# A two-layer graph network on one core: layer 0's edge pipeline five steps deep with the score last, the source table built first, register loads moved ahead of the last sums

## The chip, the cores and the metric

The kernel runs on one core of one Trainium2 chip. The metric is device time in microseconds of one execution of the whole program. The kernel before takes 4132.12 us, the median of three runs (4129.28 to 4132.3).

## What is computed

A graph of 6250 nodes with 64 features and 206250 edges sorted by destination goes through two attention layers. Cut to what matters:

```
# layer 0
s_src, s_dst = h_trans @ a1, h_trans @ a2
e     = leaky_relu((s_src[src] + s_dst[dst] + bias) * scaling, 0.2)
exp_e = exp(e - segment_max(e, dst)[dst])
h_neigh = segment_sum(h_msg[src] * (exp_e / (segment_sum(exp_e, dst)[dst] + 1e-9)), dst)
h_out = leaky_relu(x + h_neigh + (x * h_neigh) @ W2.T + b2, 0.2)
x = layernorm(x + h_out)
# layer 1
h, eh = x @ W_fc.T, edge_attr @ W_fcr.T
alpha = segment_softmax(eh, dst)               # one softmax for each of 64 columns
x = layernorm(x + relu(segment_sum(alpha * (h[src] + eh), dst) + h @ loop_W))
```

## The kernel before, in words

The edges are cut into two halves, and each half into 202 chunks of 512 edges; step k of a loop handles chunk k of both halves, 1024 edges in 8 slots of 128 (`SPC`). Edges lie on partitions. Both layers run the same kind of loop, `run_steps`: a prologue of 16 steps written out, a hardware loop of bodies of 8 steps, and the last steps written out again. Every engine has its own `step0` (layer 0) or `step1` (layer 1), and inside it stands work on several chunks: `lagged(m, u, lag)` gives chunk k = step - lag. Layer 0 runs six steps past the last chunk, layer 1 five.

GpSimd's queue holds the gathers: `gather` (L517) fetches for each slot the rows of 128 source nodes by an indirect DMA into a ring of eight chunk buffers, `zring`, with indices from the table `srcT`. In layer 0 the first eight chunks come from `x`, the others from `xtab`, a copy of x with the node's score appended. A buffer is free once the sums of its chunk are done. A few slots are fetched row by row by SyncE (`help_gather`, into `landed`) and ScalarE (`fetch_act`, into `landed_act`, eight requests a step), which takes one slot off the gathers of some chunks. The first gather needs `srcT`. At the start the source numbers come in as rows, VectorE casts them (L1035), TensorE transposes them (`rows_transposed`, L816), and VectorE copies them to `srcT` (L1056). Ahead of that transpose TensorE's queue has the product of the attention weights (L821, L822), and ahead of the copy VectorE's queue has what is made of it (L1040 to L1045). `by_step`, a table of windows by step from which each VectorE step loads its registers (`step_meta`, L372), is cleared by VectorE (L1120).

A step of layer 0 on VectorE, in order: the register load and the windows of chunk k-6 added into `acc` (L1208), the destination score of the edges of k-1 (L1240 to L1248), the score of k-2, which needs the gathered rows (L1271 to L1277, `es`), score minus maximum of k-4 (L1284, `pd`), two max scans of k-3 (L1160, L1162), and the one-hots of k-4 weighted by exp (L1301). ScalarE takes the exponentials (L587 `fac`, L675 `pe_`), spreads the score over columns (L682) and then makes its row requests (L659). TensorE has the sums of k-5 (L875), the turning of the score of k-2 (L895), the turning of the maxima of k-3 (L904), and the factor products (L850).

At a layer's end the two halves are joined: `join_products` (L857, L858) ahead of the last sums, `join_factors` (L1180 to L1187) ahead of the last windows, `join_halves` behind them with a register load (`chunk_meta`, L365), two multiplies (L1318) and the addition at the seam (L1320), from which the rest of the layer starts. In layer 1 a step of TensorE begins with the sums of k-4, behind which stands the turning of exp of k-3 (L987); ScalarE copies that out (L762), and VectorE, once the rows have landed (L1437), forms the values (L1440).

The order of each queue is written out by hand, as `step0` of VectorE shows in part:

```
                k, s4, _, s2, _ = lagged(m, u, 2)
                z8, n8 = ring(m, u, 2)
                ...
                    rows_landed(L, m, k, z8, n8)
                ...
                k, s4, _, s2, n2 = lagged(m, u, 4)
                ...
                    dve.wait_ge(s_max_turned, k + 1)
```

## Time and profile before

| | us |
|---|---|
| median of three runs | 4132.12 |
| the profiled execution, its own time | 4138.13 |
| its span, first to last instruction | 4136.2 |
| GpSimd busy | 3026.5 (73%) |
| TensorE busy | 2900.5 (70%) |
| VectorE busy | 2418.9 (58%) |
| ScalarE busy | 646.9 (16%) |
| first gather of layer 0 starts | 19.78 |
| first gather of layer 1 starts | 2092.69 |

The profiled execution took 1.9 us more than its span, and 6.0 more than the median of the runs. The mean clock that was granted to TensorE is 0.608 of full speed. Start times in the rows below are microseconds from the span's start; "idle" is the engine's own idle time ahead of the instruction, and the name behind the arrow is what ended it.

### The profile page before, as it was taken

How to read it: one execution, taken by the hardware profiler on the slowest of the kernel's cores; microseconds unless marked ns; L12 is line 12 of the kernel's file. 1: busy time of each engine (PE TensorE's matmuls, PEld its weight loads, DVE VectorE, ACT ScalarE, POOL GpSimd, SP SyncE). 2: the span in 40 equal slices, each digit the busy share in tenths (PEclk: the TensorE clock that was granted, in tenths of full speed). 3: DMA queues.
4: the chain of work that ended last, by engine and by line, in shares of the span. 5: the costliest groups of instructions: out<-in, count | busy, mean ns of one | idle time of the engine just before them, and what ended most of it. 6: DMA issues, size and time to landing. Idle time of an engine off the chain costs nothing.

```text
span 4136.2 us, 88821 instructions
## 1 busy us (share of the span) xinstructions
PE 2900.5 (70%) x15386; PEld 2619.8 (63%) x15387; DVE 2418.9 (58%) x5325; ACT 646.9 (16%) x1629; POOL 3026.5 (73%) x3205
## 2 busy tenths in 40 slices
PE   3766666666666666666778777777777777778774
PEld 3766666666666666666766666666666666666664
DVE  6765555655555555555665555555555555555556
ACT  1111111101101111100231111111111112112112
POOL 6777777777777777777357777777777777777774
PEclk7555555555555555555576777777767777666665
DMA  5211211111111121121033333333333223333321
GB/s 145 47 43 42 45 42 43 45 42 43 44 43 42 42 45 42 42 44 43 19 76 66 70 69 68 66 68 73 66 67 74 66 66 71 70 67 68 72 64 25
DMA packets 383896, 235.25 MB, mean 57 GB/s; under 512 B 299623, under 2 KB 306068, under 8 KB 382837
## 3 DMA queue, kind: packets, MB, share of 16 engines
q0 software_dynamic: 100864, 104.99, 12.7%
q10 hardware_dynamic: 250822, 108.40, 10.9%
q1 hardware_dynamic: 31406, 15.06, 1.5%
q14 instruction: 778, 6.37, 0.5%
q8 instruction: 26, 0.43, 0.0%
HBM read 222.87 MB, written 5.30 MB: 55 GB/s over the span
## 4 chain that ended last, share of the span: by engine, by line
POOL 65%; issue 22%; PE 7%; DVE 3%; DMA 2%; ACT 1%; DVEq 0%; ACTq 0%; SPq 0%
POOL zring L517 65%; DMA zring<-xtab,srcT 2%; PE ps L875 2%; PE ps L895 2%; PE ps L904 1%; PE ps L850 1%; ACT arena L682 1%; DVE arena L1455 0%; PE ps L920 0%; DMA wl<-in_L_gnn_W_att_b_dram 0%; DVE small L1340 0%; DVE ts L1271 0%; DVE ubb L1273 0%; DVE pd L1284 0%; DVE small L1325 0%
## 5 line engine op out<-in xcount | busy, mean ns | idle before, releaser
L517 POOL DMA_INDIRECT zring<-htab,srcT x1576 | 1495.0, 949 | 501.3 <-issue 480.6
L517 POOL DMA_INDIRECT zring<-xtab,srcT x1512 | 1433.3, 948 | 461.2 <-issue 442.6
L895 PE MATMUL ps<-ident,arena 128*128 128x128 f32 x1616 | 419.1, 441 | 454.4 <-ACT arena L682 454.4
L875 PE MATMUL ps<-arena,big 128*128 128x32 f32 x3232 | 554.7, 336 | 228.8 <-issue 121.2
L875 PEld LDWEIGHTS ps<-arena,big 128*128 128x128 f32 x3232 | 534.9, 259 | 264.3 <-issue 263.5
L895 PEld LDWEIGHTS ps<-ident,arena 128*128 128x128 f32 x1616 | 359.8, 328 | 481.2 <-ACT arena L682 429.4
L1208 DVE SCALAR_TENSOR_TENSOR acc<-acc,fac,ps 65x32 f32 (+1 forms) x808 | 165.4, 243 | 650.1 <-issue 597.4
L1160 DVE TENSOR_TENSOR_SCAN ps<-neg,arena,ps 128x512 f32<-128x512 bf16 x402 | 517.8, 1288 | 46.9 <-issue 22.8
L875 PE MATMUL ps<-arena,zring 128*65 128x32 f32 x3232 | 395.5, 297 | 211.4 <-issue 126.0
L875 PEld LDWEIGHTS ps<-arena,zring 128*65 128x65 f32 x3232 | 370.6, 229 | 226.9 <-issue 226.9
L1162 DVE TENSOR_TENSOR_SCAN arena<-neg,ps 128x512 f32<-128x512 bf16 x404 | 493.0, 1220 | 13.9
L850 PEld LDWEIGHTS ps<-drop,pick 128*128 128x128 f32 x1616 | 362.2, 295 | 169.9 <-issue 168.7
L1013 PE MATMUL ps<-WRd,big 128*128 128x128 f32 x1616 | 305.0, 347 | 204.9 <-DVE big L1437 204.5
L1437 DVE TENSOR_TENSOR big<-ps,zring 128x512 f32<-128x512 f32 x202 | 139.4, 690 | 446.7 <-DMA zring<-htab,srcT 446.6
L1013 PEld LDWEIGHTS ps<-WRd,big 128*128 128x128 f32 x1616 | 264.9, 248 | 212.0 <-DVE big L1437 211.6
L904 PEld LDWEIGHTS ps<-ident,arena 128*128 128x128 f32 x1616 | 361.8, 329 | 2.9 <-DVE arena L1162 0.4
L904 PE MATMUL ps<-ident,arena 128*128 128x2 f32 x1616 | 353.7, 341 | 0.2 <-DVE arena L1162 0.2
L850 PE MATMUL ps<-drop,pick 128*128 128x1 f32 x1616 | 333.3, 310 | 1.5 <-ACT fac L587 0.6
L1005 PE MATMUL ps<-big,WRd 128*128 128x512 f32 x404 | 314.7, 874 | 8.2 <-DVE big L1417 5.9
L772 ACT ACTIVATE big<-ps 128x512 f32<-128x512 f32 x202 | 120.6, 597 | 926.1 <-PE ps L1013 806.0
L587 ACT ACTIVATE fac<-ps 128x2 f32<-128x2 f32 x404 | 67.8, 168 | 876.9 <-PE ps L850 425.8
L762 ACT ACTIVATE big<-ps 128x512 f32<-128x512 f32 x202 | 120.3, 596 | 472.2 <-PE ps L987 470.5
(183 smaller groups left out, 2606.7 us busy)
## 6 DMA issues: line engine op xcount, KB each, us to landing
neg<-negd ACTq DMA_DIRECT2D x404, 128.0 KB
landed<-xtab SPq DMA_DIRECT2D x3072, 0.3 KB
landed<-htab SPq DMA_DIRECT2D x3072, 0.2 KB
big<-in_edge_attr_dram ACTq DMA_DIRECT2D x101, 256.0 KB
arena<-in_edge_attr_dram ACTq DMA_DIRECT2D x100, 256.0 KB
zring<-htab,srcT POOLq DMA_INDIRECT x1576
landed_act<-xtab ACTq DMA_DIRECT2D x1536, 0.3 KB
landed_act<-htab ACTq DMA_DIRECT2D x1536, 0.2 KB
```

What stands on the lines that cost most here:

```text
L517: g.indirect_dma_start(zz[k % NZ][0:rows_, s, 0:w], None, tab[:, :], bass.IndirectOffsetOnAxis(ap=srcT[0:rows_, k * SPC + s:k * SPC + s + ...
L772: act.activation(edT[s2], bank(0), ACT.Copy).then_inc(s_edge_out, 1)
L850: last = pe.matmul(bank(7, h, h + 1), pick[:, h, :], drop[:, s2:s2 + 1], start=True, stop=True)
L875: last = pe.matmul(bank(5 + s % 2, 0, NW)[0:rows_, :], lhs[b][:, s, 0:rows_], oh[s2][:, s, 0:NW], start=s < 2, stop=s >= SPC - 2)
L895: last = pe.matmul(bank(s2, i * P, (i + 1) * P), eb[:, i * P:(i + 1) * P], ident[:, :], start=True, stop=True)
L904: last = pe.matmul(bank(2, 2 * i, 2 * i + 2), M[s2][:, i * P:(i + 1) * P], ident[:, 0:P:D], start=True, stop=True)
L1005: pe.matmul(bank(1), WRd[:, :], edT[s2], start=True, stop=True).then_inc(s_eh_turned, 1)
L1013: last = pe.matmul(bank(2, i * P, (i + 1) * P), edT[s2][:, i * P:(i + 1) * P], WRd[:, :], start=True, stop=True)
L1160: dve.tensor_tensor_scan(forward, neg[p4][:, off:off + CH], scores, prev, ALU.add, ALU.max).then_inc(L["fwd_done"], 1)
L1162: dve.tensor_tensor_scan(M[s2][:, ::-1], neg[p4][:, off + CH:off:-1], forward[:, ::-1], -BIG, ALU.add, ALU.max).then_inc(L["max_done"], 1)
L1208: dve.scalar_tensor_tensor(win, win, fac[0:rows_, 2 * s4 + h:2 * s4 + h + 1], bank(5 + h, 0, NW)[0:rows_, :], ALU.mult, ALU.add).then_inc( ...
L1437: dve.tensor_tensor(Y, bank(2), z[z8][:, 0:SPC * D], ALU.add).then_inc(s_sum_h_eh, 1)
```

## The change

Layer 0's pipeline is one step shorter: sums at lag 4 instead of 5, windows at lag 5 instead of 6, five trailing steps. On VectorE the difference `pd` stands right behind the windows, the one-hots of k-4 ahead of the scans, and the score of k-2 last. On ScalarE the spread of the score stands behind the row requests. On TensorE the turning of the score stands last, and in layer 1 the turning of exp stands ahead of the sums. At the start, `rows_transposed(1)` stands ahead of the attention product, and the copies to `srcT` ahead of what is made of that product; `by_step` has 8 instead of 12 numbers a step and is cleared by GpSimd. At each layer's end the register loads of the last steps stand ahead of the last chunk's wait for rows (`kept`), the load for the join stands in `join_factors`, and one multiply takes both ends of the seam.

```
-STEP = 12
+STEP = 8
...
+            g.memset(by_step[:, :], 0).then_inc(s_const, 1)
...
@@ ScalarE, step0
+                load_flags(L, m, u, 0)
+                keep_act(L, m, u, b, z0, XW, L["sum_done"])
+                fetch_act(L, m, u, b, xtab, XW)
+
                 k, s4, _, _, _ = lagged(m, u, 2)
                 if live(m, k):
                     act.wait_ge(s_score, k + 1)
...
-                load_flags(L, m, u, 0)
-                keep_act(L, m, u, b, z0, XW, L["sum_done"])
-                fetch_act(L, m, u, b, xtab, XW)
...
-            run_steps(act, 6, step0, ahead=WIDE, body=WIDE)
+            run_steps(act, 5, step0, ahead=WIDE, body=WIDE)
@@ TensorE
+            rows_transposed(1)
             pe.wait_ge(s_watt, 16 * 4)
...
-            rows_transposed(1)
...
-                sums(L, m, u, 5, z0, NZ, D + 1)
-
-                k, _, _, s2, _ = lagged(m, u, 2)
-                if live(m, k):
-                    pe.wait_ge(s_score_spread, k + 1)
...
+                sums(L, m, u, 4, z0, NZ, D + 1)
...
                 fac_products(L, m, u, 3)
 
+                k, _, _, s2, _ = lagged(m, u, 2)
+                if live(m, k):
+                    pe.wait_ge(s_score_spread, k + 1)
...
@@ TensorE, step1
-                k, _, _, _, _ = lagged(m, u, 4)
-                if live(m, k):
-                    pe.wait_ge(s_values, k + 1)
-                    pe.wait_ge(s_exp_out, k + 1)
-                sums(L, m, u, 4, V, 2, P)
-
                 k, _, _, s2, _ = lagged(m, u, 3)
...
                     last.then_inc(s_exp_by_edge, 1)
+
+                k, _, _, _, _ = lagged(m, u, 4)
+                if live(m, k):
+                    pe.wait_ge(s_values, k + 1)
+                    pe.wait_ge(s_exp_out, k + 1)
+                sums(L, m, u, 4, V, 2, P)
@@ VectorE, setup: the copies to srcT move ahead of dve.wait_ge(s_vsp, 1)
+            dve.wait_ge(s_rowT, 1)
+            for h in range(2):
+                last = dve.tensor_copy(halves(srcT)[h], ps[:, h * HT:(h + 1) * HT])
+            chain(last)
+            dve.sem_inc(s_srcT, 1)
+
             dve.wait_ge(s_vsp, 1)
...
-            chain(dve.memset(by_step[:, :], 0))
-            for lag, lo, width in ((1, 0, 3), (4, 3, 1), (6, 4, 3), (3, 7, 1), (5, 8, 3)):
+            dve.wait_ge(s_const, NCONST + 1)
+            for lag, lo, width in ((1, 0, 3), (4, 3, 1), (5, 4, 3), (3, 7, 1)):
@@ VectorE, join_factors
                 dve.sem_inc(L["join_ready"], 1)
+                apart(dve)
+                seam_at["column"] = chunk_meta(dve, 0, 3)[2:]
@@ VectorE, step0
+                at_step = m * UNROLL + u
+                if isinstance(m, int) and at_step >= NCH + 2:
+                    mid, far, far_0, far_1 = kept[at_step]
+                else:
+                    apart(dve)
+                    near, near_0, near_1, mid, far, far_0, far_1 = step_meta(dve, m, u, 0, 7)
+                add_windows(L, m, u, 5, D + 1, far, (far_0, far_1))
...
                 k, s4, _, s2, _ = lagged(m, u, 2)
...
                 if live(m, k):
+                    if isinstance(k, int) and k == NCH - 1:
+                        for late_step in range(1, 4):
+                            apart(dve)
+                            kept[at_step + late_step] = step_meta(dve, m, u + late_step, 3, 7)
                     rows_landed(L, m, k, z8, n8)
...
-            run_steps(dve, 6, step0)
+            run_steps(dve, 5, step0)
@@ VectorE, join_halves
-                apart(dve)
-                at_ = chunk_meta(dve, 0, 3)[2:]
                 dve.wait_ge(L["acc_done"], NCH * SPC)
-                for h in range(2):
-                    one = acc[0:rows_, ds(at_[0] + h * SHIFT, 1)]
-                    chain(dve.tensor_scalar(one, one, join[0:rows_, 6 + h:7 + h], None, ALU.mult))
+                ends = acc[0:rows_, ds(at_[0], 2 * SHIFT)].rearrange("p (h c) -> p h c", h=2)[:, :, 0:1]
+                chain(dve.tensor_tensor(ends, ends, join[0:rows_, 6:8].unsqueeze(2), ALU.mult))
@@ VectorE, step1
+                at_step = m * UNROLL + u
+                if isinstance(m, int) and at_step >= NCH + 3:
+                    far, far_0, far_1 = kept[at_step]
+                else:
+                    apart(dve)
+                    far, far_0, far_1, mid = step_meta(dve, m, u, 4, 8)
...
+                    if isinstance(k, int) and k == NCH - 1:
+                        for after in (1, 2):
+                            apart(dve)
+                            kept[at_step + after] = step_meta(dve, m, u + after, 4, 7)
                     rows_landed(L, m, k, z8, n8)
```

Where the instructions stand now, at three places. TensorE's queue at the start of the program (`wl` holds the weights, `ident` and `arena` the identity and the rows to turn), first before:

```order
L821 MATMUL ps<-wl 128x65 [waits attention_weights_loaded,const_ready]
L822 MATMUL ps<-wl 128x65
L816 MATMUL ps<-ident,arena 128x128 [waits rows_converted]
L816 MATMUL ps<-ident,arena 128x128 x11
L816 MATMUL ps<-ident,arena 128x80
```

and in the changed kernel:

```order
L818 MATMUL ps<-ident,arena 128x128 [waits rows_converted,const_ready]
L818 MATMUL ps<-ident,arena 128x128 x11
L818 MATMUL ps<-ident,arena 128x80
L824 MATMUL ps<-wl 128x65 [waits attention_weights_loaded]
L825 MATMUL ps<-wl 128x65
```

The transposes no longer stand behind the wait for the attention weights.

VectorE's queue in layer 0, the step in which the last chunk's score (`es`) is formed, before, from the score to the next step's register load:

```order
L1271 TENSOR_TENSOR ts<-us,zring 128x8 [waits sdst_of_edges,z_loaded_10]
L1273 TENSOR_TENSOR ubb<-ts,biasT 128x8 [waits score_parts_done]
L1277 SCALAR_TENSOR_TENSOR es<-ubb 128x8 [waits exponents_ready,score_parts_done]
L1284 TENSOR_TENSOR pd<-es,ps 128x8 [waits exp_ready,maxima_turned]
L1160 SCALAR_TENSOR_TENSOR ps<-neg,arena,ps 128x512 [waits neg_loaded_00,bnd_done0,maxima_turned,scores_turned]
L1162 SCALAR_TENSOR_TENSOR arena<-neg,ps 128x512 [waits fwd_done0]
L1171 TENSOR_SCALAR drop<-arena 128x1 [waits fac_product0,max_done0]
L1173 SCALAR_TENSOR_TENSOR bndM<-arena,bnd,bndM 128x1
L1300 COMPARE_AND_BRANCH [waits exp_ready,sum_done0]
L1301 TENSOR_TENSOR arena<-ps,pe_ 128x8x32
```

and in the changed kernel, from the scans of the chunk before it:

```order
L1162 SCALAR_TENSOR_TENSOR ps<-neg,arena,ps 128x512 [waits neg_loaded_00,bnd_done0,maxima_turned,scores_turned]
L1164 SCALAR_TENSOR_TENSOR arena<-neg,ps 128x512 [waits fwd_done0]
L1173 TENSOR_SCALAR drop<-arena 128x1 [waits fac_product0,max_done0]
L1175 SCALAR_TENSOR_TENSOR bndM<-arena,bnd,bndM 128x1
L372 TENSOR_LOAD by_step x3
L1316 TENSOR_TENSOR ts<-us,zring 128x8 [waits sdst_of_edges,z_loaded_10]
L1318 TENSOR_TENSOR ubb<-ts,biasT 128x8 [waits score_parts_done]
L1322 SCALAR_TENSOR_TENSOR es<-ubb 128x8 [waits exponents_ready,score_parts_done]
L1209 COMPARE_AND_BRANCH [waits sum_done0,fac_ready0]
```

The score has moved behind the scans, three register loads stand directly ahead of it, and none stands between it and the next step's windows.

TensorE's queue in layer 1, the step of the last chunk's exp, before (`arena,big` are the one-hots and the values, `ident,big` the turning of exp):

```order
L365 TENSOR_LOAD meta [waits acc_done1,onehot_ready1,values_ready,exp_by_edge_out]
L872 COMPARE_AND_BRANCH
L875 MATMUL ps<-arena,big 128x32 x8
L872 UNCONDITIONAL_BRANCH
L880 MATMUL ps<-arena,big 128x128 x8
L878 UNCONDITIONAL_BRANCH
L987 MATMUL ps<-ident,big 128x128 [waits values_ready,exp_by_edge_out,exp_turned]
L987 MATMUL ps<-ident,big 128x128 x3
```

and in the changed kernel:

```order
L983 MATMUL ps<-ident,big 128x128 [waits values_ready,exp_by_edge_out,exp_turned]
L983 MATMUL ps<-ident,big 128x128 x3
L365 TENSOR_LOAD meta [waits acc_done1,onehot_ready1,values_ready,exp_by_edge_out]
L874 COMPARE_AND_BRANCH
L877 MATMUL ps<-arena,big 128x32 x8
L874 UNCONDITIONAL_BRANCH
L882 MATMUL ps<-arena,big 128x128 x8
L880 UNCONDITIONAL_BRANCH
```

The turning of exp has changed places with the sums of the chunk before it.

## Rows read from the trace of the kernel before

**Rows 1.** The page, part 4: the chain of waits by engine.
```profile
POOL 65%; issue 22%; PE 7%; DVE 3%; DMA 2%; ACT 1%; DVEq 0%; ACTq 0%; SPq 0%
```

**Rows 2.** Groups by line (busy us, mean ns | idle us before): the gathers behind the first 64.
```profile
L517 POOL DMA_INDIRECT zring<-xtab,srcT x1512 | 1433.3, 948 | 461.2 <-issue 442.6 <-PE ps L875 18.6
```

**Rows 3.** The chain before the first gather: start us, us, what.
```profile
2.66 10.73 DMA wl<-in_L_gnn_W_att_b_dram
...
14.61 2.90 PE ps L816 x13
...
17.53 1.92 DVE srcT L1056 x2
...
19.78 1.14 POOL zring L517
```

**Rows 4.** Busy time by stretch, the first 20 us: each engine, granted clock, DMA share, GB/s.
```profile
0.00:20.00 20.00, 5.03 (x23) 4.44 (x24) 5.90 (x13) 4.20 (x4) 4.22 (x28) 1.00 0.93 194
```

**Rows 5.** Timeline of the setup: start us, us, engine, line, out<-in [idle <-releaser].
```profile
1.03 1.45 POOL L495 MEMSET arena<- 128x1617 int32 x1
...
6.53 1.03 DVE L1035 CAST arena<-hh 128x1664 f32<-128x1664 int32 x1 [3.93 <-DMA hh<-in_src_dram]
```

**Rows 6.** Timeline: the sums of chunk 0, and the first gather of chunk 8.
```profile
92.92 1.95 PE L875 MATMUL ps<-arena,zring 128*65 128x32 f32 x16
...
104.25 0.94 POOL L517 DMA_INDIRECT zring<-xtab,srcT  x1 [0.30 <-issue]
```

**Rows 7.** Timeline: a VectorE product and a gather beside it.
```profile
111.74 0.68 DVE L1266 TENSOR_TENSOR arena<-zring,vsd 128x512 f32<-128x512 f32 x1
111.78 1.45 POOL L517 DMA_INDIRECT zring<-xtab,srcT  x1 [0.30 <-issue]
```

**Rows 8.** Timeline of layer 0's loop: steps not held up, then one that waits for rows.
```profile
201.35 0.17 DVE L1271 TENSOR_TENSOR ts<-us,zring 128x8 f32<-128x8 f32 x1
...
209.47 0.16 DVE L1271 TENSOR_TENSOR ts<-us,zring 128x8 f32<-128x8 f32 x1
...
293.55 0.18 DVE L1271 TENSOR_TENSOR ts<-us,zring 128x8 f32<-128x8 f32 x1 [1.86 <-DMA zring<-xtab,srcT]
...
294.59 0.63 ACT L682 ACTIVATE arena<-es 128x512 f32<-128x512 f32 x1
...
295.27 2.08 PE L895 MATMUL ps<-ident,arena 128*128 128x128 f32 x8 [3.04 <-ACT arena L682]
...
297.07 3.10 ACTq L659 DMA_DIRECT2D landed_act<-xtab  x8
```

**Rows 9.** The chain at the end of layer 0's edge loop.
```profile
1992.51 2.28 DMA zring<-xtab,srcT
...
2008.10 1.23 DVE arena L1162
...
2012.34 1.96 PE ps L875 x16
...
2015.72 1.97 PE ps L875 x16
...
2018.78 0.75 DVEq L365
...
2020.28 1.10 DVE acc L1320
```

**Rows 10.** The chain at the end of layer 1's edge loop.
```profile
4065.61 0.97 DVEq L372
...
4068.14 3.61 PE ps L875 x16
...
4073.32 0.70 DVE big L1440
...
4075.81 3.63 PE ps L875 x16
```

**Rows 11.** Timeline: VectorE at the last landing of layer 1.
```profile
4069.75 0.69 DVE L1437 TENSOR_TENSOR big<-ps,zring 128x512 f32<-128x512 f32 x1 [1.84 <-DMA zring<-htab,srcT]
```

More of the change, by code:

```diff
@@ L907, in step0 @@
                 fac_products(L, m, u, 3)
+                k, _, _, s2, _ = lagged(m, u, 2)
+                if live(m, k):
+                    pe.wait_ge(s_score_spread, k + 1)
+                    if late(m, k - 1):
+                        pe.wait_ge(L["max_done"], k - 1)
+                    for i in range(TPC):
+                        last = pe.matmul(bank(s2, i * P, (i + 1) * P), eb[:, i * P:(i + 1) * P], ident[:, :], start=True, stop=True)
+                    last.then_inc(s_score_turned, 1)
             pe.wait_ge(s_tab, 1)
-            run_steps(pe, 6, step0)
+            run_steps(pe, 5, step0)
             L = layers[0]
@@ L1048, in _ @@
             metas = meta[:, :].rearrange("p (k n) -> p k n", n=META)
-            def halves(t):
-                return [t.rearrange("p (t h) -> p h t", h=2)[:, h, :] for h in range(2)]
-            dve.wait_ge(s_rowT, 1)
-            for h in range(2):
-                last = dve.tensor_copy(halves(srcT)[h], ps[:, h * HT:(h + 1) * HT])
-            chain(last)
-            dve.sem_inc(s_srcT, 1)
             dve.wait_ge(s_xp, 48)
@@ L1447, in _ @@
             chain = Chain(dve, L["dve_epi"])
-            join_halves(L, P, chain)
+            join_halves(L, P, chain, seam_at["column"])
             for t in range(NG + 2):
```

71 lines of the change are left out of this document (32 added, 39 removed).

## The prediction

> **What bounds the kernel.** I read the page's chain of waits first, then the groups by line, then the chain and the timeline at the four seams: before the first gather, at the end of each edge layer, and in one period of the loop between. The chain is the gather on GpSimd for 65% of the span (4136.2 us, in the table above), and most of the 22% "issue" is the gap between two gathers [rows 1]. The gathers of layer 0 behind the first 64 took 948 ns each, with 461.2 us of idle time over 1512 of them, 0.305 us each [rows 2]: one every 1.25 us, almost never waiting for anybody. Each edge loop is 1576 such gathers (in layer 0 1512 and the first 64). So an edit inside the loop is worth nothing unless it makes the step longer than a chunk's gathers (8 x 1.25 = 10.0 us, for some chunks 7 x 1.25 = 8.8 us). What can pay is what lies before the first gather, and between the last landing of a layer and the end of its `join_halves`. That is where the parts of this change are priced.
>
> **Source rows turned first.** Now the attention weights land at 13.39 (2.66 + 10.73), two products and then the 13 transposes follow from 14.61, the copies to `srcT` from 17.53 to 19.45, and the first gather starts at 19.78 [rows 3]. But the cast that feeds the transposes ended at 7.56 (6.53 + 1.03) [rows 5]. With the transposes ahead of the attention product on TensorE and the copies ahead of `vsd` on VectorE, the row is: 7.56, a hand-over between engines (at most the 0.33 us between 19.45 and 19.78; I take 0.2), 2.9 transposes, 1.9 copies, 0.33 hand-over: first gather at 12.9 to 13.0 instead of 19.78, **6.8 us earlier**. The granted clock of those first 20 us was 1.00, 2.4 GHz [rows 4]; at 1.2 GHz the transposes would cost 2.9 more and the gain would be 3.9, my lower end. The upper end is 7.0. On GpSimd the clearing of `by_step` is now ahead of the gathers: 1664 numbers on one partition, priced by the 1617-wide clearing of 1.45 us at 1.03 [rows 5]. As the last memset of that queue it ends near 6.5, long before 12.9, so it is free; were it not covered it would cost those 1.45 us. Everything behind the gathers in the queue moves with them, since each waits only for the one ahead of it.
>
> Is the ring free early enough? The ninth chunk's first gather starts at 104.25 and needs the sums of chunk 0, which ended at 94.87 [rows 6]: 9.4 us in hand. The gathers come 6.8 sooner, the sums come one step sooner in the pipeline (a step there is 8 to 9 us) and VectorE's setup loses its 3 us wait and the clearing. So the margin grows. Cost: nothing.
>
> A gather is not always 0.94 long: the one at 111.78 took 1.45 beside a VectorE product whose two inputs both lie in SBUF, started at 111.74 [rows 7]. Three short copies of the setup (`iota`, `pick`) now fall beside gathers. Bounds: 0, and 3 x 0.5 = 1.5 us; I take 0.3, as they are short. The Trainium skill, SBUF — State Buffer, "Who interferes with whom", says that a VectorE instruction with two SBUF inputs, or a copy in a two-port mode, keeps GpSimd off the shared ports for its whole length. The trace agrees for the product. By that rule the copies cost at most their own length, about 0.6 us, and the sum would be -11.9 rather than -12.2.
>
> **First layer, inside the loop.** The step on VectorE keeps its instructions; only their order changes. Left unforced it takes 8.1 us (201.35 to 209.47 from one score to the next), and in steady running it waits 1.86 us for the chunk's rows [rows 8]. The score now stands last, so the step ends with that wait. Who is late next? The spread of the score on ScalarE (0.63) and the four turning products (2.08) [rows 8] give the scans their input 2.9 us after the score; ahead of the scans VectorE now has the register load, the windows, the exponents' difference, the comparison and its products, and the one-hots: about 4.7 us. 1.8 us in hand. On ScalarE the spread is now queued behind the eight row requests, which end at 300.17 in the loop, 5.5 us after `pe_` is done and the spread begins at 294.59 to 294.64 [rows 8]. `pe_` now comes some 2.5 us into the step, so the requests end near 8.0, the score not before 8.1 (9.75 on average): no delay. Cost per step: nothing, covered by the 10 us of gathers.
>
> **First layer, the end.** Count from the landing of chunk 200 (1992.51 + 2.28 = 1994.79) [rows 9]. Before: the scans of chunk 201 end at 2009.33 (14.5), the sums of chunk 200 run from 2012.34, those of 201 from 2015.72, and the seam's addition ends at 2021.38 (26.6). After:
> - score of 200 at 0.7, spread and turned by 3.5, its scans and their two small followers (1.3 + 1.2 + 0.4) to 6.4;
> - then the three register loads, of four numbers each, that now stand ahead of the last score. A load of four took 0.97 [rows 10], with its gaps 1.05: to 9.6. This is a cost, 3.2 us, on the path;
> - score of 201 at 10.2, spread and turned 13.0, scans to 15.6: 1.1 **later** than before;
> - from there on the old path was 12.05 long. The sums of 200 (1.96 between 2012.34 and the last pair of products) have already run: 1.8 less. The load ahead of the join (0.75 and some 0.5 around it) has run in the shadow of the last sums: 1.2 less. One multiply instead of two: 0.3 less. 12.05 - 3.3 = 8.8.
> The end is at 24.4 instead of 26.6: **2.2 us**. Bounds: if the three loads overlap like one, 2 more (4.2); if each costs 1.5 and the scans find their scores late, 2 less (0.2).
>
> **Second layer.** In the loop TensorE now turns exp(k-3) before the sums of k-4. Both finish inside the 10 us of gathers: nothing. At the end it counts: the last rows land just before 4069.75, where VectorE had waited 1.84 for them [rows 11], but the last values wait until 4073.32, because the turning of exp stood behind 3.61 us of sums that began at 4068.14 [rows 10]. Turned first it is done before 4068, and the last values follow the addition at once (end near 4071.1). Then the sums of 200 end as before at 4071.75, windows 4072.5, the pair of join products 4072.8, and after 0.7 for TensorE's load the last sums start at 4073.5 instead of 4075.81: 2.3 less. Behind them the join's load (0.8 to 1.0) and one multiply (0.3) are gone: 1.2 less. The two loads placed ahead of the last landing fill that wait, so they are nearly free. **3.5 us**, bounds 2.3 and 4.2.
>
> **Sum.** -6.8 + 0.3 - 2.2 - 3.5 = -12.2. Against the profiled execution (4138.13, span 4136.2) that is 4125.9; the three runs shown have their median 6 lower, at 4132.12, so I give 4119.9. That is 0.30%. A difference under 0.2% (8.3 us) counts as none, about what a measurement of this kernel can tell.
>
> **Rivals.**
> 1. *The loads eat the first layer's end.* Three loads stand on the path before the last score. For it: they are in VectorE's own queue and nothing else hides them. Against: 1.2 + 1.8 us of other savings. If the end gains nothing or loses 1, the whole is -9 to -10, 4122.5; with a weak second layer too (2.3), -8: at the bound. 18%.
> 2. *The start gives less*: transposes at 1.2 GHz (2.9 more), or early gathers that are longer while the input loads fill the DMA queues. -6 to -9.5, 4124.5. Against: from 19.78 to 104.25 there are 64 gathers, 1.32 us each, only 0.07 more than later [rows 3, 6], with the loads still running at first. 9%.
> 3. *Slower: ScalarE's queue.* The spread waits behind the row requests. It decides once these end later than the score plus the slack (1.8 us ahead of the scans and 1.9 us of waiting for rows): they would have to stretch by 3.7 us, from 5.5 to over 9. Each microsecond beyond costs about 190 steps x 1 us = 190 us; at 0.1 us already +7 net (4139). For it: the first requests of the loop come before the very first spread. Against: the 1.86 us of waiting [rows 8]. 4%.
> 4. *It does more*: loads that overlap, or TensorE at 2.4 GHz in the last two sums of layer 1, half of 3.61 each. -15 to -17, 4116. 7%.
> 5. *The order does not reach the chip*, say the gathers wait for something else: -5.7, 4126.4. 2%.
>
> The forecast keeps 60%, all within 3 us of 4119.9. The 80% range reaches into rivals 1, 2 and 4: 4114.5 to 4125.5. Faster by over 0.2%: the forecast, rival 4 and two thirds of 1 and 2, about 0.80 with the rest of my doubt taken off; same 0.16; slower 0.04.
>
> **What would show it.** The first gather near 13.0; gathers still 0.94 + 0.30 with no wait for the sums; the first layer's last gather about 6.5 us earlier; from the landing of chunk 200 to the end of the seam 24.4 us in the first layer; in the second the last values directly behind the last landing and 3.5 us less from landing to seam. Wrong would be: VectorE waiting for the turned scores in each step, a first gather at 16 or later, or a last scan of layer 0 more than 16 us behind that landing.

## The result, and the profile after

The changed kernel takes **4201.05 us** (median of four runs, three at 4200.3 to 4201.51 and one at 4220.03) against 4132.11 before in the same series: ratio 1.018, 95% interval 1.0167 to 1.0193. The prediction was 4119.9, with 0.04 for slower. It is slower by 69 us, and by 81 us over the forecast. The profiled execution took 4200.3, its span is 4198.5, its mean granted clock 0.82 (a misleading mean, as the last section shows; in layer 1, from 2200 to 4050 us, it is 0.65, before 0.71).

The page's chain, part 4, has turned over: TensorE leads it, where GpSimd had 65% [rows 1].

```profile
PE 39%; POOL 30%; issue 15%; DVE 8%; ACT 3%; ACTq 2%; DVEq 2%; DMA 1%; SPq 0%
```

The start, from the timeline of the changed kernel (start, us, engine, line, idle and releaser in brackets):

```profile
4.74 1.49 POOL L508 MEMSET by_step<- 1x1664 int32 x1
6.59 1.03 DVE L1037 CAST arena<-hh 128x1664 f32<-128x1664 int32 x1 [3.99 <-DMA hh<-in_src_dram]
7.82 2.92 PE L818 MATMUL ps<-ident,arena 128*128 128x128 f32 x13 [7.82 <-DVEq L1038]
...
10.78 1.91 DVE L1047 CAST srcT<-ps 128x808 uint32<-128x808 f32 x2 [2.79 <-PE ps L818]
...
13.04 1.14 POOL L518 DMA_INDIRECT zring<-in_x_dram,srcT  x1 [6.80 <-DVEq L1049]
```

The first gather is at 13.04, as forecast (12.9 to 13.0) [rows 3, 5]. The end of layer 0, from its chain:

```profile
1984.63 0.18 DVE ts L1316
...
1991.05 0.23 DVEq L372
1991.29 0.82 issue
1992.10 0.96 DVEq L372
...
1993.14 0.96 DVEq L372
...
1994.22 0.18 DVE ts L1316
...
1997.62 1.30 DVE ps L1162
...
2008.13 1.10 DVE acc L1333
```

The score of chunk 200 starts at 1984.63, when its rows are in, and the seam ends at 2009.23: 24.6 us, forecast 24.4, and 26.6 before [rows 9]. The three loads are there with the 3.2 us they were priced at (1991.05 to 1994.22). Layer 1's first gather starts at 2080.25 instead of 2092.69. So up to the middle of the program the kernel is 12.4 us ahead.

All of the loss is in layer 1's loop. Its timeline, two starts of a step of TensorE (L983):

```profile
3003.45 1.92 PE L1015 MATMUL ps<-WRd,big 128*128 128x128 f32 x8
...
3005.47 0.60 ACT L774 ACTIVATE big<-ps 128x512 f32<-128x512 f32 x1 [7.68 <-PE ps L1015]
...
3005.96 0.62 ACT L781 ACTIVATE big<-big 128x512 f32<-128x512 f32 x1
...
3006.64 0.66 PE L983 MATMUL ps<-ident,big 128*128 128x128 f32 x4 [1.27 <-ACT big L781]
...
3007.58 2.80 PE L877 MATMUL ps<-arena,big 128*128 128x32 f32 x16 [0.29 <-issue]
...
3010.20 1.09 PE L999 MATMUL ps<-ident,big 128*128 128x128 f32 x4
...
3011.09 1.91 PE L1007 MATMUL ps<-big,WRd 128*128 128x512 f32 x2
...
3012.79 0.85 PE L852 MATMUL ps<-drop,pick 128*128 128x1 f32 x4
...
3013.51 2.00 PE L1015 MATMUL ps<-WRd,big 128*128 128x128 f32 x8
...
3016.78 0.66 PE L983 MATMUL ps<-ident,big 128*128 128x128 f32 x4 [1.26 <-ACT big L781]
```

Read it as a ring. TensorE's last eight products of a step (L1015) release ScalarE's copy of the edges (L774: `edT` has two buffers, and the copy waits on `s_eh_by_edge` for one to come free). ScalarE's exp (L781) stands behind that copy in its queue. TensorE's next step begins with the turning of that exp (L983), and everything of the step is queued behind it. Nobody can run ahead: 1.26 us of waiting and 8.9 of TensorE make 10.14 us, and the gathers need 9.76 for a chunk (1972.3 us over 202 chunks where nothing held them up, in run e1 below). In the kernel before the step began with the sums, which do not need the exp, and ScalarE's pair ran beside them.

The groups by line show who now waits: TensorE's turning for exp 262.2 us, where VectorE's wait for rows fell from 446.6 us to 24.5. VectorE's addition to the rows in the kernel before, and TensorE's turning in the changed one:

```profile
L1437 DVE TENSOR_TENSOR big<-ps,zring 128x512 f32<-128x512 f32 x202 | 139.4, 690 | 446.7 <-DMA zring<-htab,srcT 446.6
...
L983 PE MATMUL ps<-ident,big 128*128 128x128 f32 x808 | 145.6, 307 | 262.2 <-ACT big L781 262.2
```

The gathers hardly show it. They run up to eight chunks ahead in `zring`, and GpSimd waited only 6.7 us for a buffer to come free. From the first to the last they took 1986.8 us instead of 1974.7, which uses up the 12.4 us of lead, so that the last one starts at 4067.06, as before. The rest of the debt is paid behind the last gather: its chain ends at the seam at 4145.1, 78.1 us behind the last gather's start, against 15.5 before.

```profile
4139.28 3.50 PE ps L877 x16
...
4144.04 1.10 DVE acc L1333
```

**The clock inside the step.** The ring alone would not be long enough. Near the start of layer 1 the same ring, in the timeline of TensorE, took 6.64 to 6.93 us:

```profile
2130.71 0.66 PE L983 MATMUL ps<-ident,big 128*128 128x128 f32 x4 [1.53 <-ACT big L781]
2131.45 1.96 PE L877 MATMUL ps<-arena,big 128*128 128x32 f32 x16
2133.26 0.63 PE L999 MATMUL ps<-ident,arena 128*128 128x128 f32 x4
2133.72 1.02 PE L1007 MATMUL ps<-big,WRd 128*128 128x512 f32 x2
2134.59 0.50 PE L852 MATMUL ps<-drop,pick 128*128 128x1 f32 x4
2134.95 1.14 PE L1015 MATMUL ps<-WRd,big 128*128 128x128 f32 x8
2137.35 0.66 PE L983 MATMUL ps<-ident,big 128*128 128x128 f32 x4 [1.26 <-ACT big L781]
```

The busy time by stretch in the 10.14 us step (columns: stretch, its length, busy us of TensorE, its weight loads, VectorE, ScalarE and GpSimd, granted clock, DMA share, GB/s):

```profile
3007.60:3008.60 1.00, 1.00 (x9) 1.00 (x9) 0.64 (x2) 0.28 (x3) 0.86 (x1) 0.95 0.94 177
3008.60:3010.40 1.80, 1.80 (x10) 1.80 (x10) 0.69 (x1) 0.51 (x2) 1.33 (x2) 0.50 1.02 226
...
3013.00:3014.00 1.00, 1.00 (x7) 1.00 (x6) 0.96 (x1) 0.00 (x0) 0.69 (x2) 0.50 0.12 20
3014.00:3015.50 1.50, 1.50 (x8) 1.26 (x6) 1.47 (x2) 0.00 (x0) 1.19 (x2) 0.56 0.18 32
3015.50:3016.70 1.20, 0.01 (x1) 0.00 (x0) 0.42 (x3) 1.09 (x3) 0.90 (x2) 1.00 0.14 26
```

TensorE is at 2.4 GHz (1.00) when this step begins, falls to 1.2 GHz (0.50) in the middle of the sums while it is busy, and comes back about when its last products end, so that it waits for exp at full clock. Most steps repeat this: 128 of the 176 in the middle of the layer lasted 10.0 to 10.2 us. The others, one of which begins at 3026.87 with the turning itself slow (1.12 us) and its sums at 3.61, lasted up to 10.9. In the step shown the sums take 2.8 us instead of 1.96, `eh_turned` (L1007) 1.9 instead of 1.02, the last eight products 2.0 instead of 1.14, and with the two small groups that is 3.4 us on a ring of 6.6. Here the clock fell in busy stretches and was back at 1.00 in the idle one. The Trainium skill, TensorE: Matmul & The Clock Gate, section HAM oscillation, has long waits of TensorE for DMA bring its clock down. These steps have no such wait: TensorE idles for 1.26 us, for ScalarE, and after that its clock is at 1.00. So what brought it down here was something else, which no run shows.

### The profile page after: what moved, and what is told of

It reads as the page before. It is cut to its first block, busy times and chain, and to the rows that moved or that the text cites. A ratio compares the mean times of both kernels' runs of the same rounds, so it can differ in the third digit from the quotient of the medians.

```text
span 4198.5 us, 88748 instructions
## 1 busy us (share of the span) xinstructions
PE 3150.4 (75%) x15386; PEld 2769.8 (66%) x15387; DVE 2426.8 (58%) x5321; ACT 649.7 (15%) x1629; POOL 3032.2 (72%) x3206
## 4 chain that ended last, share of the span: by engine, by line
PE 39%; POOL 30%; issue 15%; DVE 8%; ACT 3%; ACTq 2%; DVEq 2%; DMA 1%; SPq 0%
POOL zring L518 30%; PE ps L877 14%; PE ps L1007 8%; PE ps L1015 7%; PE ps L999 4%; PE ps L983 3%; PE ps L852 3%; ACT big L781 2%; DVE ps L1162 2%; DVE arena L1164 2%; ACTq L600 1%; DVEq L372 1%; DVE arena L1476 0%; PE ps L922 0%; DVE ps L1260 0%
## 5 line engine op out<-in xcount | busy, mean ns | idle before, releaser
L877 PEld LDWEIGHTS ps<-arena,big 128*128 128x128 f32 x3232 | 584.0, 279 | 98.1 <-issue 97.8
L877 PE MATMUL ps<-arena,big 128*128 128x32 f32 x3232 | 608.4, 356 | 51.8 <-issue 51.2
L852 PEld LDWEIGHTS ps<-drop,pick 128*128 128x128 f32 x1616 | 414.0, 331 | 204.3 <-issue 204.3
L1007 PE MATMUL ps<-big,WRd 128*128 128x512 f32 x404 | 381.3, 1047 | 0.0
L852 PE MATMUL ps<-drop,pick 128*128 128x1 f32 x1616 | 368.9, 332 | 0.0
L1015 PE MATMUL ps<-WRd,big 128*128 128x128 f32 x1616 | 359.5, 393 | 1.6 <-DVE big L1458 1.6
L983 PE MATMUL ps<-ident,big 128*128 128x128 f32 x808 | 145.6, 307 | 262.2 <-ACT big L781 262.2
L687 ACT ACTIVATE arena<-es 128x512 f32<-128x512 f32 x202 | 126.9, 628 | 1382.0 <-DVE es L1322 1322.5
L774 ACT ACTIVATE big<-ps 128x512 f32<-128x512 f32 x202 | 120.6, 597 | 1402.0 <-PE ps L1015 1390.9
L1015 PEld LDWEIGHTS ps<-WRd,big 128*128 128x128 f32 x1616 | 329.8, 302 | 1.7 <-DVE big L1458 1.7
L983 PEld LDWEIGHTS ps<-ident,big 128*128 128x128 f32 x808 | 93.8, 152 | 303.5 <-ACT big L781 265.5
```

Source lines behind the costliest of these rows:

```text
L852: last = pe.matmul(bank(7, h, h + 1), pick[:, h, :], drop[:, s2:s2 + 1], start=True, stop=True)
L877: last = pe.matmul(bank(5 + s % 2, 0, NW)[0:rows_, :], lhs[b][:, s, 0:rows_], oh[s2][:, s, 0:NW], start=s < 2, stop=s >= SPC - 2)
L983: last = pe.transpose(bank(4, i * P, (i + 1) * P), Ex[s2][:, i * P:(i + 1) * P], ident[:, :])
L1007: pe.matmul(bank(1), WRd[:, :], edT[s2], start=True, stop=True).then_inc(s_eh_turned, 1)
L1015: last = pe.matmul(bank(2, i * P, (i + 1) * P), edT[s2][:, i * P:(i + 1) * P], WRd[:, :], start=True, stop=True)
```

## The experiments

Each was compared with the kernel before, run on the same chip (its medians 4131.9 to 4133.2). The first three (e1 to e3) test the ring; in them a low clock was at most a rival that had to explain the loss by itself, and the two together came in only after e7 had missed. A step's length below is the distance between the starts of the turning of exp (`exp_by_edge`) in steps 21 to 196, from the timeline. `eh_turned` is the product group L1007 (L1005 before).

### Is it the order in layer 1?

**e1**: the changed kernel with one edit on TensorE, sums first again (their two waits move with them).

```
             def step1(m, u):
...
+                sums(L, m, u, 4, V, 2, P)
+
                 k, _, _, s2, _ = lagged(m, u, 3)
...
                     last.then_inc(s_exp_by_edge, 1)
...
-                sums(L, m, u, 4, V, 2, P)
```

> The changed kernel with one part undone: in layer 1 TensorE's step begins with the sums of k-4 again, the turning of exp of k-3 behind them. Theory T (the new order closes a ring in layer 1: the step's last products release ScalarE's copy of the edges, behind which its exp stands, and TensorE's next step now begins with the turning of that exp, so that ScalarE's 1.26 us and TensorE's 8.9 us add up to a step of 10.1 us, above the 9.75 us of a chunk's gathers): all of the loss is gone, the gathers bound layer 1 again, about 4118 us (12.4 us won by the first gather of layer 1, 1.2 at the end). Rival C (the granted clock of TensorE in layer 1 fell from 0.71 to 0.65 for another reason, and its work alone is too long): still about 4200. Rival K (the register loads and the narrower by_step slow VectorE's step of layer 1): still about 4200.

Measured 4121.47 (4119.87 to 4122.85), ratio 0.9973 (0.9962 to 0.9984). The whole loss is gone: this one swap costs 79.6 us.

**e2**: the kernel before with that swap alone (turning first).

> The kernel before with that one part of the change alone: the turning of exp ahead of the sums in layer 1. Theory T: layer 1 is as slow as in the changed kernel, 75 us longer from its first gather to its seam: about 4207 us, with VectorE no longer waiting for rows there and TensorE waiting for ScalarE's exp in some 200 steps. Rivals C and K: about 4132, since neither the first layer nor the loads are touched.

Measured 4220.09, ratio 1.0203 (1.0177 to 1.0229); 87 us more than before. Its four runs are two pairs, at 4210 and at 4230, as one run of the changed kernel lay 20 us above the rest, so what the other parts of the change take off again can't be read from it closely. TensorE waits 260.8 us for exp, as in the changed kernel, and its loop's mean step is 10.24 us in both. Nothing else of the change is needed for the loss. In e2 the gathers do show it: GpSimd waited 47.1 us for free buffers, since the head of eight chunks, some 80 us, was used up before the layer's end.

**e3**: the changed kernel, turning first kept, but on ScalarE the exp of k-2 ahead of the copy of the edges.

```
+                k, _, _, s2, n2 = lagged(m, u, 2)
...
+                    act.activation(Ex[s2], Xs, ACT.Exp).then_inc(s_exp_turned, 1)
+
                 k, _, _, s2, n2 = lagged(m, u, 0)
...
                     act.activation(edT[s2], bank(0), ACT.Copy).then_inc(s_edge_out, 1)
 
-                k, _, _, s2, n2 = lagged(m, u, 2)
...
-                    act.activation(Ex[s2], Xs, ACT.Exp).then_inc(s_exp_turned, 1)
```

> The changed kernel, TensorE's order kept, but on ScalarE in layer 1 the exp of k-2 ahead of the copy of the turned edges of k. Theory T: the ring is open, because the exp no longer stands behind a copy that waits for the step's last products; the step is at most TensorE's own 8.9 us, under the gathers: about 4116 us, and TensorE's 262 us of waiting for exp mostly gone. Rival P (TensorE's own serial work of a step is too long whatever it waits for): 4180 or more.

Measured 4122.14, ratio 0.9973 (0.9963 to 0.9983). TensorE does the same work in the same order and the loss is gone, since exp no longer stands behind the copy that TensorE releases. So turning first is harmful only through ScalarE's queue.

**e13**: the changed kernel, only the four factor products (L852) behind the eight products instead of ahead of them, so that they leave the ring.

> The changed kernel, in layer 1 TensorE's four factor products (0.50 to 0.85 us) behind the eight products that release ScalarE's copy, instead of ahead of them. T and TC: that takes them off the ring (they run under ScalarE's 1.26 us), so the step at low clock shrinks from 10.14 to about 9.4, under the gathers' 9.75, and the loss is gone: 4120 to 4123. Rival (TensorE's own work is too long at this order): 4195 or more.

Measured 4123.12, ratio 0.9976 (0.9967 to 0.9985): a second way to take 0.5 to 0.85 us off the ring, with the same effect. TensorE still waits for exp there, 0.8 us a step, but the step is held by the gathers. Between 2200 and 4050 TensorE is busy 1574 us, the changed kernel has 1568, and its mean granted clock is 0.63 against 0.65. So neither a TensorE that is busy for this share of the time (85%) nor a clock that is low on the mean makes the loss by itself; per step it was busy 8.3 us here and 8.7 in the changed kernel.

### How long must the ring be?

The copy L774 is cut into pieces, which only makes ScalarE's part of the ring longer. **e7** has it in four pieces, and **e8** has the same cut in e1, where there is no ring:

```
-                    act.activation(edT[s2], bank(0), ACT.Copy).then_inc(s_edge_out, 1)
+                    for q in range(4):
+                        piece = act.activation(edT[s2][:, q * P:(q + 1) * P], bank(0, q * P, (q + 1) * P), ACT.Copy)
+                    piece.then_inc(s_edge_out, 1)
```

> The changed kernel, with ScalarE's copy edT cut into four pieces of 128 columns: some 0.25 to 0.5 us more of ScalarE in every step of layer 1, nothing else. Theory T (the step of layer 1 is a ring of TensorE's products and ScalarE's copy and exp): each step grows by that, 10.14 -> 10.4 to 10.65, so 45 to 95 us more, 4246 to 4296. Rival (TensorE's own work is the bound, ScalarE's pair only happens to stand there): as changed, 4201.

> The same cut of the copy in e1 (sums first in layer 1). Theory T: ScalarE's pair lies beside the sums (2.8 us), so the added 0.25 to 0.5 us cost nothing: 4121 to 4124, as e1. Rival (ScalarE's time counts in every order): 4165 or more.

e8 did what was expected (4120.94, e1 had 4121.47). **e7 went against the theory**: 4120.49, ratio 0.9971 (0.996 to 0.9981), 80 us *faster* than the changed kernel although its ring is longer. Its timeline of TensorE shows the ring in two lengths:

```profile
2536.59 0.66 PE L985 MATMUL ps<-ident,big 128*128 128x128 f32 x4 [1.45 <-ACT big L783]
2537.57 1.96 PE L879 MATMUL ps<-arena,big 128*128 128x32 f32 x16 [0.32 <-issue]
...
2541.06 1.14 PE L1017 MATMUL ps<-WRd,big 128*128 128x128 f32 x8
2543.64 0.81 PE L985 MATMUL ps<-ident,big 128*128 128x128 f32 x4 [1.45 <-ACT big L783]
2544.59 3.62 PE L879 MATMUL ps<-arena,big 128*128 128x32 f32 x16
...
2551.09 1.14 PE L1017 MATMUL ps<-WRd,big 128*128 128x128 f32 x8
2553.86 0.74 PE L985 MATMUL ps<-ident,big 128*128 128x128 f32 x4 [1.64 <-ACT big L783]
```

A step wholly at 2.4 GHz is 7.05 us here, one with the sums at 1.2 GHz 10.2. In stretches the two alternate and the loop catches up with the gathers; in others 10.32 comes again and again. That is 0.18 more than 10.14, less than the 0.25 to 0.5 that had been forecast; TensorE's wait for exp grew by 0.23. From here the theory was ring and clock together, and the dose was varied:

> The changed kernel with ScalarE's copy edT cut in two. After e7 (cut in four: steps of 10.32 us where TensorE ran at 1.2 GHz, but half of its steps at 7.03, and the loss gone) there are two theories. T (ring alone, its length is all): 4201 plus about 0.1 us a step, 4215 to 4225. TC (ring and clock together: the loss needs the ring to be longer than a chunk's gathers, which it is only while TensorE has 1.2 GHz in most of each step; a ring of other length can fall out of that pattern): anything from 4120 to 4225, but with the time going by the mean matmul durations: near 4201 or above if the eh_turned products keep a mean of about 1061 ns, near 4121 if they fall to 950 or less.

> The changed kernel with the copy in four pieces and the exp in two: ScalarE's part of the ring longer again, by 0.15 to 0.3 us over e7. T (length alone) fell with e7. TC: steps of 10.45 to 10.6 where TensorE is at 1.2 GHz, 7.2 to 7.3 where it is at 2.4 GHz; as in e7 both occur, and the total is 4119 to 4130 if the fast steps are a third or more. Rival L (e7's recovery was an accident of one length): back to 4240 or more with a mean of 1061 ns for the eh_turned products.

> The changed kernel with ScalarE's copy edT in eight pieces: about 0.5 us more of ScalarE on the ring than with four. Long steps (1.2 GHz) about 10.7 to 10.9, short ones (2.4 GHz) about 7.4 to 7.6. TC: both kinds occur; with the shares of e7 (about a third short) 4130 to 4160; mean duration of the eh_turned products under 1000 ns. T (length alone): 10.8 in every step, 4310 or more.

| kernel | ScalarE's copy | wait of TensorE for exp, us a step | mean step | steps under 8 | steps of 10.1 and more | mean of one `eh_turned` product, ns | time |
|---|---|---|---|---|---|---|---|
| before | sums first | | 9.79 | 78 | 66 | 869 | 4132.1 |
| changed | whole | 1.29 | 10.24 | 0 | 172 | 1061 | 4201.05 |
| e11 | two | 1.38 | 10.05 | 12 | 159 | 1028 | 4190.28 |
| e7 | four | 1.52 | 9.71 | 35 | 102 | 953 | 4120.49 |
| e12 | four, exp in two | 1.60 | 9.93 | 24 | 130 | 984 | 4151.23 |
| e14 | eight | 1.73 | 10.26 | 11 | 165 | 1026 | 4224.97 |
| e13 | whole, factors off the ring | | 9.79 | 16 | 101 | 978 | 4123.12 |

(176 steps each; the waits are from the groups by line between 2200 and 4050, divided by the steps there; e7's mean is under the gathers' pace because its ring made up a debt of its first steps.) The time follows the mean step: e11 at 10.05 and e12 at 9.93 lie between e7 and the changed kernel. (e14 has the changed kernel's mean within 0.02 and 24 us more: its first 20 steps took 20 us longer.) It follows the length of ScalarE's part in no direction. Among the kernels with the ring it goes roughly with the share of steps in which TensorE keeps 2.4 GHz, and so does the duration of the same product; e11 and e14, with 12 and 11 short steps, still differ by 0.2 us. In the kernel before and in e13 steps of both kinds also come from chunks whose rows are early or late, so there the two counts say nothing of a ring. e12 had been put at 4119 to 4130 on the condition of a third of short steps; it had one in seven. e14 missed its range (4130 to 4160) on the slow side, with few short steps (11), and missed the length-alone figure (4310) by more. Its long steps had been put at 10.7 to 10.9; the median step of the changed kernel, e11, e12 and e14 is 10.14, 10.21, 10.20 and 10.23, though ScalarE's part grew by 0.44. Longer waits were made good by products at 2.4 GHz, as a step of e14 shows, with 1.14 for the last eight products where the changed kernel had 2.0:

```profile
3028.13 1.04 PE L985 MATMUL ps<-ident,big 128*128 128x128 f32 x4 [1.70 <-ACT big L783]
...
3035.47 1.14 PE L1017 MATMUL ps<-WRd,big 128*128 128x128 f32 x8
3038.30 0.97 PE L985 MATMUL ps<-ident,big 128*128 128x128 f32 x4 [1.70 <-ACT big L783]
```

The group of `eh_turned` in the changed kernel and in e7 in that stretch (line, busy us, mean ns), first the changed kernel:

```profile
L1007 PE MATMUL ps<-big,WRd 128*128 128x512 f32 x362 | 346.5, 1061 | 0.0
```

and e7:

```profile
L1009 PE MATMUL ps<-big,WRd 128*128 128x512 f32 x380 | 324.7, 953 | 0.0
```

### Would more work for TensorE do it without the ring?

**e16, e17**: e3, which has no ring, with TensorE's four products that turn the edges done two and three times over the same result.

```
-                    for i in range(TPC):
+                    for i in [i % TPC for i in range(2 * TPC)]:
```

The edit of e17 has 3 instead of the 2.

> e3 (exp first on ScalarE, so no ring; 4122) with the four products that turn the edges in layer 1 done twice, the second time over the same result: in each step 0.5 us more of TensorE at 2.4 GHz, 0.9 at 1.2 GHz. In e3 a step at 1.2 GHz took 9.73 from turning to turning (3018.57 to 3028.30), the next 0.6 to 1.0 more is over the 9.76 of the gathers. Clock theory: steps of 10.4 to 10.7 in a row, TensorE's mean busy per step up by more than the added work and the time at 4122 to 4200, up where the shares say so. Ring-only theory (length at 2.4 GHz is far below the gathers'): no ring, so 4122.

> The same with the four products three times: 1.0 us more a step at 2.4 GHz, 1.8 at 1.2 GHz. At 1.2 GHz the step is 11.5, at 2.4 GHz 6.5. Clock theory: the pattern of low clock is nearly permanent, 4200 or more. Ring-only theory: 4122 again.

Measured 4122.17 and 4121.36 (ratios 0.9976 and 0.9975, e3 0.9973): the added work costs nothing without the ring. The nearly permanent low clock that had been forecast for e17 did not come, so these two do not test it; e13, with the lowest mean clock of all and no loss, comes nearest. Between 2200 and 4050 TensorE's busy time rose only from 1396 us to 1428 and 1464, though e17's turning took 379 us instead of 159, because the other products became shorter (`eh_turned` 840, 783, 715 ns). The mean granted clock rose with the work, 0.71, 0.75, 0.79. My reading is that where TensorE has to wait for rows anyway, a stretch at 1.2 GHz is made good in the next wait, and that it costs time only where a ring passes it on. No run held the clock low to show it.

### The parts that were to pay

**e6**: the kernel before with the start alone changed.

> The kernel before with the start of the program alone changed: source rows turned ahead of the attention product, copies to srcT ahead of vsd, by_step cleared by GpSimd. Forecast of the prediction: 6.8 us earlier first gather, 0.3 given back, so 4126.5 (ratio 0.9984). If the 3.4 us that layer 0's gathers gave beyond that come from the new order of the loop, the stretch from first to last gather of layer 0 stays at 1977.7 as before; if they come from the start (setup work that overlapped the gathers less), it becomes 1974.3 and the time about 4123.

Measured 4125.53, ratio 0.9983 (0.9974 to 0.9993), 7.3 us less than its kernel before; forecast 6.5. The stretch from the first to the last gather of layer 0 was 1974.1, but among the kernels with the new start and one and the same layer 0 it went from 1973.4 to 1978.8 in one profiled execution each. So the 3.4 us that the changed kernel seemed to have gained there (1974.3 against 1977.7) can't be put down to anything.

**e4**: the changed kernel with sums first in layer 1, except in the last two steps.

> The changed kernel with the sums first in all of layer 1's steps but the last two, where the turning of exp stands first as the change has it. Theory T: 2.3 us less than the run with the sums first throughout, as the last values follow the last rows: about 4116 us. If the turning's place matters nowhere: the same as that run.

Measured 4120.61 (4118.9 to 4121.39). From the last gather to the seam 11.7 us, e1 13.0, before 15.5: the turning gives 1.25 at the end, not 2.3. The times of e1, e3 and e4 had been put at 4118, 4116 and 4116 and came out 3 to 6 us higher.

**e5**: e4 with layer 0's three loads behind the last score.

```
                 if live(m, k):
-                    if isinstance(k, int) and k == NCH - 1:
-                        for late_step in range(1, 4):
-                            apart(dve)
-                            kept[at_step + late_step] = step_meta(dve, m, u + late_step, 3, 7)
                     rows_landed(L, m, k, z8, n8)
...
+                    if isinstance(k, int) and k == NCH - 1:
+                        for late_step in range(1, 4):
+                            apart(dve)
+                            kept[at_step + late_step] = step_meta(dve, m, u + late_step, 3, 7)
```

> As e4, and in layer 0 the three register loads of the last steps stand behind the last score (es) on VectorE instead of ahead of it. They lay on the path of layer 0's end with 3.2 us; behind the score 2.9 us of spread and turning cover them. My theory: seam end 2.5 to 3.2 us nearer to the last landing (24.6 -> about 21.8), so about 4118 (e4: 4120.6). Rival: the spread and turning are not the next thing VectorE waits for, or the loads hold up the next windows instead: no difference to e4.

Measured 4118.84 (4116.44 to 4121.24). The end of layer 0 came 1.0 nearer to the landing, not 2.5, and the runs overlap with those of e4. Its chain shows why:

```profile
1991.20 0.09 DVE ts L1321
...
1993.70 0.96 DVEq L372
...
1996.15 0.44 DVE arena L1295
...
1997.25 1.96 PE ps L877 x16
```

The score is 3 us earlier, and the loads end where they ended before. The windows, the difference and the one-hots come behind them, and the sums wait for the one-hots. The loads are VectorE's own time, and moving them within its queue only helps where VectorE waits.

**e15**: e4 with the loads one step earlier still, where it waits for the rows of chunk 200.

```
-                    if isinstance(k, int) and k == NCH - 1:
-                        for late_step in range(1, 4):
+                    if isinstance(k, int) and k == NCH - 2:
+                        for late_step in range(2, 5):
```

> As e4, but layer 0's three loads one step earlier, ahead of the score of the chunk before the last, where VectorE waits 2 to 2.4 us for rows. If the loads cost their own VectorE time wherever no wait covers them (e5: 1 us gained of 3.2), here the wait covers about 2.4 of 3.1: from the landing of chunk 200 to the end of the seam 22 to 22.5 us instead of 24.6, 1.0 to 1.6 less than e5; time about 4118. Rival: the score of chunk 200 itself is late by all three loads and the whole end with it: no gain over e4 (4120.6).

Measured **4117.05** (4115.96 to 4119.24), ratio 0.9962 (0.9949 to 0.9976), the best of the study: from the last gather to the seam of layer 0 20.3 us, against 21.9 in the changed kernel and 23.9 before. The 20.3 are 0.7 less than in e5 (21.0), where 1.0 to 1.6 had been expected. Its median is 1.8 under e5's, with overlapping runs.

**e9** (e4, e5 and e3 together) and **e10** (turning first in every step, with e3's order and e5's loads):

> The changed kernel with three edits together: sums first in layer 1 except in the last two steps (e4), layer 0's three loads behind the last score (e5), and ScalarE's exp ahead of its copy of the edges in layer 1 (e3). The ends of e4 and e5 stay, the order on ScalarE should add nothing in the loop: 4118.8 as e5. Rival: the exp first brings the last step's turning forward too, up to 0.6 us less.

> The changed kernel (exp turned first in every step of layer 1), with ScalarE's exp ahead of its copy and layer 0's loads behind the last score. If the ring through ScalarE's queue was all that was wrong with turning first, this is e3 with e5's microsecond: 4119 to 4121, no wait of TensorE for exp, and no step of 10.1 us in a row longer than the gathers allow. If turning first costs something of its own: 4123 or more.

Measured 4121.62 (4119.51 to 4123.17) and 4120.68 (4119.53 to 4123.07). Both hold e5's edit, and neither reached its 4118.84; e9, put at 4118.8, missed by 2.8, so e5's microsecond does not stand out of the spread. With the ring cut, turning first in every step costs nothing and gains nothing that these runs can tell.

## Why the prediction was wrong

Point by point, as it put its terms:

- **Start, 6.8 less 0.3.** Right: 13.04 instead of 19.78, and e6 by itself gave 7.3. The excess of the first 69 gathers over 0.944 us was 4.5 us in total before and 3.7 after, so the 0.3 for the copies did not appear.
- **First layer, inside the loop, nothing.** Right in cost: GpSimd waited 1.5 us for sums in the whole layer. But the engines wait for each other otherwise than before, which the prediction did not say. From 400 to 1900 us TensorE's sums wait 397.8 us for VectorE's one-hots (L1286; before, 76.8 for its windows), and VectorE's windows 128.9 for ScalarE's `fac`. The gathers cover it all, and VectorE's wait for rows is nearly what it was (189.4 us, before 194.9). Rival 3 (ScalarE's queue) did not happen.
- **First layer, the end, 2.2.** Right: 24.6 against 24.4 from landing to seam, 2.0 less. Rival 1 named the three loads as the risk; their price was right, and e15 shows what they still cost.
- **Second layer, the end, 3.5.** Right in sum, wrong in its parts: e4 gave 3.7, of which the turning 1.25 (2.3 forecast) and the rest 2.5 (1.2 forecast).
- **Second layer, in the loop.** This is the step that failed: "In the loop TensorE now turns exp(k-3) before the sums of k-4. Both finish inside the 10 us of gathers: nothing." It cost 80 us. TensorE's work was counted, its new wait was not: the first instruction of its step now waits for the last one of ScalarE's, which stands behind a copy that waits for the last one of TensorE's. The terms of the start and of both ends were followed through the queues; this one had two short sentences and no rival, and none of the signs of being wrong looked at layer 1's loop.

Without that step the kernel is e4, 4120.61, for which the sum gave 4119.9. That nearness is in part luck, as the misses of the second layer's end cancel.

The ring alone would still have looked harmless by the rows of before. TensorE was busy 1413 us from 2200 to 4050, over 189 steps, 7.5 a step, and with 1.26 of waiting that is 8.7, under 9.76. By the rows it needed the other half too, that a step which no longer waits for rows stays at 1.2 GHz for most of its length. The rows for it were there: in the chain at the end of layer 1 sixteen sums took 3.61 [rows 10], and rival 4 counted their half as a chance of gain, where it should have been priced as a risk in the loop.

**What is shown and what is open.** Shown: the ring through ScalarE's queue is needed (e1, e2, e3, e13). More work for TensorE without the ring costs nothing (e16, e17). A mean clock of 0.63 with the ring shortened costs nothing (e13). The same ring at 2.4 GHz is 6.6 to 7.1 us and can't be the bound (rows of the changed kernel and of e7). Open: what decides at which product of the ring the clock falls and returns, and so why a copy in four pieces escapes and one in eight does not. No run held the clock fixed, so its part is read from rows and not from an edit. Kernels that the ring bounds mostly spread widely over their runs (the changed one by 20 us, e2 and e12 by 21, e11 by 14, e14 by 3), where the other experiments spread by 2 to 7. But e7 has 4118.97 to 4125.73 in eight runs and the changed kernel none under 4200.3, so e7's escape is no accident of a run.

## What to carry to other kernels

When an instruction is moved to the front of an in-order queue, follow its wait back through the other engines' queues until it ends at a load, or at your own queue. If it ends at your own, you have made a ring, and its length is the sum around it, however much slack each engine has by itself. Price that sum with TensorE at both of its clock levels. As long as a loop owes its producer less than the buffers hold (here eight chunks, some 80 us), the loss hardly shows in the producer's pace or waits but as a long tail behind its last transfer, so compare the time from the last gather to the end as well. And a load that is moved within its own queue gains only what it moves into a wait (e5 against e15).

## What the runs showed of the hardware

- TensorE's granted clock can change within a 10 us step and repeat with it: 1.00 at its start, 0.50 from the middle of the sums, 1.00 again about when its last products end. The clock was read in a few steps. By the durations most steps are alike: `eh_turned`, which takes 1.91 us for two products at 0.50 and 1.02 at 1.00, had the same mean, 1061 ns a product, in the changed kernel and in e2, and 128 of 176 steps lasted 10.0 to 10.2 us in both.
- More work for TensorE raised its mean granted clock (0.71 to 0.79 in e17, where the products that turn the edges grew by 220 us over 189 steps, 1.2 us each) and cost nothing.
- The granted clock can't be read off the mean of a long stretch alone: from 400 to 1900 us (layer 0) it is 0.50 in the kernel before and 1.00 in the changed one, while the same sums took the same time. Nor do the runs of one kernel agree: in the series of e1 the kernel before took 4132.97 us at a mean of 0.852 and 4133.09 at 0.603. The windows of both and the group of the sums, before:

```profile
400.00:1900.00 1500.00, 982.28 (x5507) 949.02 (x5508) 864.53 (x2297) 151.92 (x507) 1134.61 (x1199) 0.50 0.19 43
...
L875 PE MATMUL ps<-arena,zring 128*65 128x32 f32 x2447 | 299.5, 297 | 176.3 <-issue 99.5 <-DVE acc L1208 76.8
```

and after:

```profile
400.00:1900.00 1500.00, 1011.47 (x5535) 953.52 (x5535) 876.52 (x2306) 156.67 (x508) 1133.89 (x1200) 1.00 0.22 43
...
L877 PE MATMUL ps<-arena,zring 128*65 128x32 f32 x2464 | 301.6, 297 | 397.8 <-DVE arena L1286 397.8
```

In layer 1 the clock by short stretches and the durations of the products agree.
